# Panels of 16 reflectors instead of 32 in a blocked tridiagonalization

**Profiler page.** The page is one execution under the profiler, slowest core; times in us unless marked ns, Lnnn a source line. Parts: engine busy times, 40 slices in busy tenths (PEclk is TensorE's granted clock), DMA queues, the critical chain, the costliest instruction groups (busy, mean ns, idle before and its releaser), DMA issues. The chain is left out here.

```text
span 11559.4 us, 264250 instructions
## 1 busy us (share of the span) xinstructions
PE 6007.4 (52%) x90804; PEld 4960.1 (43%) x90804; DVE 9549.0 (83%) x51143; ACT 2211.6 (19%) x11081; POOL 37.9 (0%) x18
## 2 busy tenths in 40 slices
PE   5888888877776666555555554430000000005866
PEld 5777777766665555454444443320000000003333
DVE  7888888888888888899999999978889998994122
ACT  2222222222222222222222222210000000001100
POOL 0000000000000000000000000010000000000000
PEclk5555555555555555555555555555555555557988
DMA  0000000000000000000000000000000000000000
GB/s 20 1 1 1 1 1 1 1 1 1 1 1 1 1 1 1 1 1 1 1 1 1 1 1 1 1 2 1 0 0 0 0 0 0 0 0 9 16 15 15
DMA packets 103496, 29.98 MB, mean 3 GB/s; under 512 B 81587, under 2 KB 99763, under 8 KB 102838
## 3 DMA queue, kind: packets, MB, share of 16 engines
q1 hardware_dynamic: 102838, 23.96, 0.9%
HBM read 17.31 MB, written 6.64 MB: 2 GB/s over the span
## 5 line engine op out<-in xcount | busy, mean ns | idle before, releaser
L382 PEld LDWEIGHTS banks<-xe,parts 128*128 128x128 bf16 x78336 | 2418.5, 106 | 515.9 <-issue 253.6
L382 PE MATMUL banks<-xe,parts 128*128 128x3 bf16 x78336 | 2399.6, 167 | 397.1 <-DVE parts L177 192.1
L392 PE MATMUL banks<-dots,ones 128*128 128x1 f32 x2048 | 600.6, 362 | 1660.9 <-DVE dots L139 1660.9
L392 PEld LDWEIGHTS banks<-dots,ones 128*128 128x128 f32 x2048 | 513.2, 311 | 1814.6 <-DVE dots L139 1814.6
L1217 PE MATMUL row<-ident,key 128*128 128x128 f32 x48 | 11.8, 428 | 1909.7 <-DVEq L1152 1909.7
L1217 PEld LDWEIGHTS row<-ident,key 128*128 128x128 f32 x48 | 9.4, 225 | 1914.3 <-DVEq L1152 1914.3
L1263 DVE RECIPROCAL B<-B 128x128 f32<-128x128 f32 (+3 forms) x336 | 805.1, 2406 | 0.0
L390 PE MATMUL banks<-cpart,ones 128*128 128x32 f32 (+3 forms) x2048 | 717.6, 452 | 67.7 <-DVE cpart L216 62.7
L394 PE MATMUL banks<-dots,ones 128*128 128x1 f32 x2048 | 600.1, 362 | 176.2 <-DVE dots L139 150.4
L352 ACT ACTIVATE minus_gu<-u,minus_g 128x8 f32<-128x8 f32 (+7 forms) x1024 | 304.7, 298 | 1741.7 <-DVE u L258 1741.7
L394 PEld LDWEIGHTS banks<-dots,ones 128*128 128x128 f32 x2048 | 512.6, 311 | 263.6 <-DVE dots L139 263.6
(11 more groups left out here) (613 smaller groups left out, 13722.8 us busy)
## 6 DMA issues: line engine op xcount, KB each, us to landing
B<-in_adj_dram SPq DMA_DIRECT2D x2, 4096.0 KB, 13.8
B<-in_x_dram SPq DMA_DIRECT2D x8, 512.0 KB, 7.3
out_dram<-B SPq DMA_DIRECT2D x8, 512.0 KB, 6.4
colidx<-index_dram SPq DMA_DIRECT2D x1, 513.0 KB, 4.2
etab_all<-e_row SPq DMA_DIRECT2D x1, 512.5 KB, 3.9
tmp<-scr SPq DMA_DIRECT2D x1, 512.0 KB, 5.5
v_dram<-VW SPq DMA_DIRECT2D x16, 32.0 KB, 2.4
B<-v_dram SPq DMA_DIRECT2D x1, 512.0 KB, 3.9
```

The source lines that it names most:

```text
L382: last = nc.tensor.matmul(av[:, bo, 0:SPLIT], parts[:, k, bi, bo * P:(bo + 1) * P], xe[:, bi, :], start=(k == 0 and bi == kb), stop=(k == ...
L392: nc.tensor.matmul(f_ps, ones[:, :], dots[:, :], start=True, stop=True).then_inc(f_ready, 1)
```

**Starting point.**

| what | value |
|---|---|
| time of the profiled execution | 11561.18 us |
| its span | 11559.4 us |
| busy: TensorE matmul, VectorE, ScalarE | 6007.4 us (52%), 9549.0 us (83%), 2211.6 us (19%) |
| tridiagonalization | from about 113 us (first step's correction) to about 7664 us |
| L237, reduction of the wide product, 1024 times | 540.5 us |
| L215, product of `WVn` and `x`, 1024 times | 351.8 us |
| L173 and L177, splitting in the update | 147.2 us and 147.3 us |

**Computes.**

```python
def _L0_gnn_ref(features, A, W1, b1, W2, b2):
    deg = jnp.sum(A, axis=0) + jnp.sum(A, axis=1) - jnp.diagonal(A)
    d_inv_sqrt = jnp.where(deg > 0, jax.lax.rsqrt(deg), 0.0)
    L = jnp.diag(deg) - A
    L_norm = d_inv_sqrt[:, None] * L * d_inv_sqrt[None, :]
    _, U = jnp.linalg.eigh(L_norm)             # L_norm is 1024 x 1024
    agg = jnp.einsum('mn,bnd->bmd', U.T, features)
    h = jax.nn.relu(agg @ W1 + b1)
    return jnp.einsum('nm,bmd->bnd', U, h @ W2 + b2)
...
x = _layernorm(x + _L0_gnn_ref(x, adj, ...), axis=-1)   # x is 8 x 1024 x 128
x = _layernorm(x + _L1_gnn_ref(x, W, adj, bias), axis=-1)
```

**Change tried.**

`PW` is the number of reflectors in a panel. `NP`, the panels per block, becomes 8 instead of 4, and there are 64 panels in all. `SEG`, the steps of a segment, stays 8 in this diff, so that `SEGS` becomes 2 and `w` takes the values 16 and 32 only. `VW`, `WVn`, `VWT`, `WVT` become half as wide in their panel dimension; the inner dimension of the update's matmul becomes 32 instead of 64.

```diff
@@ -9,7 +9,7 @@
 P = 128
 N = 1024
 NB = N // P
-PW = 32
+PW = 16
 NP = P // PW
 TINY = 1e-30
```

**Outcome.** The edit cost 3.0% of the run time.

With panels of 16 reflectors the kernel takes 11923.35 us, the median of 4 runs (11919.33 to 11929.7), against 11572.74 us before: 350.6 us more, a ratio of 1.0305 with the interval 1.0287 to 1.0323. The profiled execution took 11929.7 us, its span is 11927.9 us.

What follows compares the result with a forecast made beforehand. The prediction took the tridiagonalization's steps as one loop of dependences through VectorE, with TensorE nearly setting the step at eight blocks. It summed 11570 + 680 for panel ends - 290 for narrower steps = 11960 us, range 11870 to 12060.

Steps and rivals of the forecast that it cites:

- added panel ends: Tridiagonalization: 32 more panel ends with transposes, rank update and new splitting, in which no step proceeds, add 680 us.
- shortened steps: Tridiagonalization steps: dropping widths 48 and 64 cuts about 460 us of VectorE work, of which about 290 us shortens the span.
- with fewer than eight blocks VectorE sets the step: Tridiagonalization steps: TensorE nearly sets the step at eight column blocks; with fewer blocks VectorE sets it.
- the fixed share at few blocks: Panel ends: 7 to 13 us fixed in each, the rest scaled by the chunks' columns from 41.4 us at eight blocks.
- check by sums: Panel ends: the update's three VectorE operations take 440 us, the waits ahead of them 145 and 74 us.
- The prediction's own fit: Four wide VectorE operations of the steps: their means fit 160 ns and about 1.02 ns an element.
- The estimates at six and five blocks: Steps there: TensorE's correction product already holds the wide multiply back 0.2 to 0.35 us, so perhaps 55 us saved each.
- those at four to one: Steps at four to one blocks: nearly all the shed VectorE work shortens the span, 50, 38, 26 and 13 us.
- The prediction's way to a faster kernel: Doubled panel ends cost some 400 us, waits hidden, and all 480 us of narrower operations count: about 11490 us; faster 3%.

**Why the prediction was right.**

The prediction was 11960 us, 390 us more than before; the kernel took 11923 us, 351 us more. The two terms of its sum, added panel ends and shortened steps, are the two that the runs show, and both were a little too large. One statement beside them failed: that with fewer than eight blocks VectorE sets the step. At seven blocks TensorE still does at the narrow widths.

**What decided.** The kernel became slower because a panel end (the transposes, the rank update and the new splitting that close a panel) is time in which no step proceeds, and the change doubled their number from 32 to 64 at the same price each. In the traces the panel ends sum to 643.5 us before and 1275.4 us after, 632 us more. With the doubled panel ends alone and the widths of the steps kept, the kernel took 12216 us, 643 us more than before: 632 us of it in the panel ends and 11 us in the steps, since the first step of each panel is longer than the others. A panel end costs nearly the same for 16 reflectors as for 32, since it transposes, updates and splits the same blocks: 39.9 against 40.7 us at eight blocks, 15.0 against 16.4 us at four, 4.4 against 4.5 us at one.

**The added term was said to be 680 us; it was 632 us, or 643 us with the longer first steps.** The mis-sized part is mainly the fixed share at few blocks. The prediction scaled one panel end, read at eight blocks, by the size of the update, with 7 to 13 us fixed in each, and gave 13, 10 and 8 us at three, two and one blocks. They took 11.0, 7.3 and 4.4 us, which over four added ends of each size is about 33 us. From eight to four blocks it gave 42, 34, 27, 22 and 17 us, where 39.9, 32.7, 26.8, 23.0 and 15.0 us were measured after. Its check by sums (440 us of update work, waits of 145 and 74 us) came to 659 us, closer than the 680 us that it took. Reading one more panel end, at one block, would have shown the fixed share to be too large there.

**The narrower steps were said to give back 290 us, not the 460 us of VectorE work that they shed; it was 275 us.** This is net of about 9 us that the first steps of 32 more panels cost. VectorE's four wide lines (L237, L232, L216 and L215) together shed 464 us, from 1785 to 1321 us. The prediction's own fit makes two fifths of the element part 451 us, a little under the 460 that it wrote. At eight blocks only 8 us of it shortened the steps, since TensorE's matrix-vector product sets a step of 8.3 to 8.4 us there at widths 16, 32 and 48: VectorE waits 1.4, 0.9 and 0.3 us a step for it.

At seven blocks it was 43 us (45 predicted). The prediction said that with fewer than eight blocks VectorE sets the step. At seven blocks that holds only above width 32: the steps take 7.10 us at width 16 and 7.16 at width 32, with a wait of 0.5 us a step for the product at width 16, and 7.56 and 8.16 us at widths 48 and 64. The prediction had summed the step lengths read in the trace, so this cost it nothing.

The estimates at six and five blocks (55 us each) came out at 54 and 49, those at four to one (50, 38, 26, 13) at 41, 37, 25 and 18 us. With the width capped at 32 in panels of 32, and nothing else changed, the kernel took 11338 us, 235 us less than before, where all the VectorE work shed would have made 340 us. Most of the rest had turned into waits inside the steps: under the change VectorE's wait for the matrix-vector product rose from 98.8 to 174.6 us, that for the correction's product from 85.2 to 119.1 us, and that for ScalarE's square root from 39.5 to 79.8 us.

**The prediction's way to a faster kernel was panel ends that cost VectorE's own work alone, with the waits hidden.** The waits were not hidden. The wait for the transposes grew with the number of panel ends (144.7 to 280.3 us), and so did that for the rank update (73.8 to 172.2 us). With the transposes done twice the kernel took 119 us more than with them once, and VectorE's wait for them grew by 145 us, as much as TensorE's added time (143 us): no other work covers them. With most of one of VectorE's three update operations left out (215 us of its busy time), only 70 us came back, since TensorE's rank update then set a chunk at 1.71 us where it had taken 1.80.

**The price of an element.** The prediction read 160 ns an instruction and 1.02 ns an element from the mean durations. The fixed share stayed, so the four wide lines lost 26% of their time and not two fifths. The Trainium skill, in "VectorE: DVE Perf Modes", section "The TRN2 errata — SBUF-src ops pay a fixed extra latency per instruction", gives (N+151)/0.96 ns for an fp32 `tensor_tensor`. At 512 elements that is 691 ns, and the trace has 685 on L173; at the wide multiply's new mean of 216 elements it is an estimate of 382 ns, and the trace has 377. The trace agrees within 2%.

**What to carry to other kernels.**

In a blocked factorization, write the price of a block end at each matrix size beside the price per step of a wider block, and read the block end at both the largest and the smallest size; here it took 40 us at eight blocks and 4.4 us at one, and no step overlapped it. Before counting narrower work as saved time, ask at each size which engine sets the step: of 464 us shed, 275 us came back. If a narrower prefix is what is wanted, finer segments give it without more block ends: with segments of 4 steps in the panels of 16 the kernel took 56 us less than with segments of 8. It was then still 297 us slower than before; finer segments in the panels of 32 were not run.

**What the runs showed of the hardware.**

TensorE's granted clock is 0.50, its 1.2 GHz level, through the steps, even where three-column matmuls keep it busy 5.8 us out of 7.0. In the panel end, where matmuls of 128 columns follow each other without a gap, it rises to 1.00, the 2.4 GHz level: 0.50 in the first 3.4 us of the transposes at eight blocks and 0.89 in the next 3.2 us. The same happens with the transposes done twice, and the second set is then over sooner: 49 matmuls in 5.3 us at 1.00 against 17 in 3.5 us at 0.54. A cost of TensorE that is doubled for a test can thus come back at less than its price: 119 us measured, 233 us estimated from the durations at the lower level. In the chunks that follow the rise is lost again: from 252 to 275 us the granted clock is 0.52, though TensorE is recorded busy for all 23.0 us. The Trainium skill tells of these two levels in "TensorE: Matmul & The Clock Gate", section "Part 1: The HAM clock gate (the "warmup" mystery)"; by that section activity releases the throttle. The stretches above agree for the transposes; in the steps and in the chunks TensorE was recorded busy for 5.8 of 7.0 us and for 23.0 of 23.0 us and stayed at the lower level.
